# Graph attention: VectorE adds the scores of five steps in 16 instead of six, and none of its offsets comes through PSUM

**Profile.** The page is one execution under the profiler, slowest core; times in us unless marked ns, Lnnn a source line. Parts: engine busy times, 40 slices in busy tenths (PEclk is TensorE's granted clock), DMA queues, the critical chain, the costliest instruction groups (busy, mean ns, idle before and its releaser), DMA issues.

```text
span 1251.2 us, 30616 instructions
## 1 busy us (share of the span) xinstructions
PE 1193.6 (95%) x11669; PEld 1172.8 (94%) x11669; DVE 1128.3 (90%) x1866; ACT 1147.1 (92%) x2016; POOL 320.1 (26%) x495
## 2 busy tenths in 40 slices
PE   7776999999999999999999999999999999999996
PEld 6666999999999999999999999999999999999996
DVE  7699999999999999999999999999999999999433
ACT  6896899999999999999999999999999999999995
POOL 3000014132151414123150414224141413214010
PEclk9987999999999999999999999999999999999999
DMA  9872887989988896998989897988879797987221
GB/s 231 175 151 54 150 152 133 180 161 167 164 141 167 145 188 128 182 163 161 168 137 177 144 181 138 177 169 145 167 144 178 139 181 155 168 169 128 35 35 34
DMA packets 198034, 186.55 MB, mean 149 GB/s; under 512 B 138432, under 2 KB 163072, under 8 KB 197888
## 3 DMA queue, kind: packets, MB, share of 16 engines
q0 software_dynamic: 44784, 138.17, 59.1%
q1 hardware_dynamic: 153104, 46.44, 21.2%
HBM read 281.02 MB, written 4.23 MB: 228 GB/s over the span
## 4 chain that ended last, share of the span: by engine, by line
PE 56%; ACT 15%; DVE 14%; issue 10%; DMA 3%; POOL 1%; SPq 0%; ACTq 0%; DVEq 0%; POOLq 0%
PE acc L956 47%; PE mb L941 9%; ACT mb L429 6%; DVE junk L631 5%; ACT p_sb L442 4%; DVE s_sb L641 3%; DVE t_sb L713 2%; ACT s_sb L417 1%; ACT sq L448 1%; DMA s_sb<-in_adj_dram 1%; DVE sc L650 1%; ACT ob L457 1%; DVE diag L697 1%; DMA mt<-sc 1%; DMA v<-in_x_dram 1%
## 5 line engine op out<-in xcount | busy, mean ns | idle before, releaser
L956 PE MATMUL acc<-v,p_sb 128*128 128x129 f32 x8192 | 1027.6, 279 | 0.0
L956 PEld LDWEIGHTS acc<-v,p_sb 128*128 128x128 f32 x8192 | 956.7, 192 | 0.0
L631 DVE CUSTOM_DVE_ANT_0 junk<-s_sb,brow 128x2048 bf16<-128x2048 bf16 x248 | 566.1, 2283 | 0.0
L442 ACT ACTIVATE p_sb<-mb,pbias 128x512 f32<-128x512 f32 x640 | 430.8, 676 | 22.9 <-PE acc L956 17.6
L429 ACT ACTIVATE mb<-a8row,rbias 128x512 f32<-128x512 f32 x640 | 434.3, 679 | 0.0
L442 ACT ACTIVATE p_sb<-t_sb,bias 128x512 f32<-128x512 f32 x384 | 275.8, 718 | 54.1 <-DVE t_sb L713 33.1
L367 POOL DMA_DIRECT2D s_sb<-in_adj_dram x256 | 153.8, 702 | 524.8 <-PE mb L941 493.7
L941 PE MATMUL mb<-diag,s_sb 128*128 128x128 bf16 x3072 | 262.2, 220 | 23.1 <-ACT mb L429 12.0
L941 PEld LDWEIGHTS mb<-diag,s_sb 128*128 128x128 bf16 x3072 | 214.5, 98 | 38.8 <-ACT mb L429 22.9
L713 DVE SCALAR_TENSOR_TENSOR t_sb<-a8row,nb,mt 128x512 f32<-128x512 f32 x256 | 190.7, 746 | 1.4 <-ACT p_sb L442 1.4
L713 DVE SCALAR_TENSOR_TENSOR t_sb<-a8row,nb,mb 128x512 f32<-128x512 f32 x128 | 95.4, 745 | 80.7 <-PE mb L941 79.8
(11 more groups left out here) (121 smaller groups left out, 338.9 us busy)
## 6 DMA issues: line engine op xcount, KB each, us to landing
s_sb<-in_adj_dram POOLq DMA_DIRECT2D x256, 512.0 KB, 9.8
v<-in_x_dram SPq DMA_DIRECT2D x8, 512.0 KB, 7.2
a8row<-a_rows_dram SPq DMA_DIRECT2D x16, 256.0 KB, 4.7
ob<-in_x_dram POOLq DMA_DIRECT2D x15, 256.0 KB, 5.0
out_dram<-ob SPq DMA_DIRECT2D x15, 256.0 KB, 11.9
mt<-sc SPq DMA_TRANSPOSE x64, 5.3
xb<-in_x_dram SPq DMA_DIRECT2D x1, 256.0 KB, 3.0
out_dram<-ob SPq DMA_DIRECT2D x2, 128.0 KB, 1.8
```

The lines of the kernel that those rows point to most:

```text
L442: nc.scalar.activation(p_sb[:, g % 4, :], source, ACT.Exp, bias=offset).then_inc(exp_ok, 1)
L631: V.tensor_tensor_reduce(product, mask_at(item // R, r), brow[:, k * QW:(k + 1) * QW], 1.0, -1.0, ALU.mult, ALU.max, pm[:, r, k:k + 1]).th ...
L956: last = T.matmul(acc[:, c:c + DV], p_sb[:, g % 4, r * P:(r + 1) * P], v[:, col_of(g), :], start=(j == 0 and r % 2 == 0), stop=True, skip_ ...
```

**Starting point.**

| quantity | value |
|---|---|
| median of 3 runs | 1254.48 us (1252.01 to 1269.57) |
| profiled execution, its own time | 1252.99 us |
| its span | 1251.2 us |
| PE busy | 1193.6 us (95%) |
| PEld (weight loads) busy | 1172.8 us (94%) |
| ACT busy | 1147.1 us (92%) |
| DVE busy | 1128.3 us (90%) |
| POOL busy | 320.1 us (26%) |
| DMA, software queue (adjacency, x added to the output) | 59.1% of 16 engines |
| DMA, hardware queue (transposes, scores, stores) | 21.2% of 16 engines |

**Reference program.**

```python
h = relu(layernorm(x))                      # x: 8192 x 128 f32, adj: 8192 x 8192 int32
x_tan = logmap0(h)                          # arctanh(|h|) * h / |h|, row by row
wh1 = x_tan @ a[:128]
wh2 = x_tan @ a[128:]
e = leaky_relu(wh1 + wh2.T, 0.2)            # 8192 x 8192
scores = where(adj > 0, e, -9e15)
attention = softmax(scores, axis=1)
x_tan_prime = attention @ x_tan
out = x + proj(expmap0(x_tan_prime))        # 8192 x 128 f32
```

**Patch.** The two steps whose offsets went through PSUM to VectorE are dropped: one becomes a fifth transposed step for VectorE, one goes to ScalarE, so that VectorE adds the scores of steps 3, 6, 9, 12 and 15 of each 16 and ScalarE writes those of eleven into PSUM. `sc` and `mt` grow from 16 to 20 tiles of 128 columns a quarter. VectorE's order per quarter has five slots instead of six, with the scaling of the next quarter in slot 3 (after step 12) and the end of the block before spread over other slots. VectorE makes the masks of the first four row tiles, which ScalarE made before. The squares and the scaled sums of a finished block are spread over four steps of ScalarE each, and two transposes and loads are issued ahead of a store and of the addition of x.

```diff
@@ -54,15 +54,12 @@
 
 
 
-
     QRING = 6
-    D_OF_16 = (0, 3)
-    T_OF_16 = (5, 8, 11, 13)
-    V_OF_16 = D_OF_16 + T_OF_16
+    T_OF_16 = (3, 6, 9, 12, 15)
     TC = len(T_OF_16)
     MC = (SQ - TC) * P
     BANKS, LEAD, AHEAD = 5, 3, 4
-    SQUARES_AT, TANH_AT, SCALED_AT = 9, 39, 45
+    SQUARES_AT, TANH_AT, SCALED_AT = 9, 41, 49
     CONSTANTS = (0.5, 1.5)
     C_HALF, C_3HALF = range(2)
     ROOT_MAGIC = 0x5F3759DF
...
@@ -261,10 +247,12 @@
 
         def wait_mask(engine, item):
 
-            if item < NQ * R:
-                engine.wait_ge(signs_act, item + 1)
+            if item < R:
+                engine.wait_ge(signs, item // 2 + 1)
+            elif item < NQ * R:
+                engine.wait_ge(signs_act, item - R + 1)
             else:
-                engine.wait_ge(signs, (item - NQ * R) // 2 + 1)
+                engine.wait_ge(signs, (item - NQ * R) // 2 + 1 + R // 2)
 
         def wait_entries(engine, item):
             q = item // R
@@ -316,11 +304,11 @@
                     scores(b + 1)
                 transpose(b * NQ + 2)
                 transpose(b * NQ + 3)
+                if b + 1 < NB:
+                    transpose(b * NQ + 4)
                 if b > 0:
                     store(b - 1)
-                if b + 1 < NB:
-                    transpose(b * NQ + 4)
-                else:
+                if b + 1 == NB:
                     sp.dma_start(xb[:, :, :], rows(x, b)).then_inc(xb_in, 16)
             for pair in range(2):
                 sp.wait_ge(last_ok, pair + 1)
...
@@ -403,9 +390,9 @@
                 if b > 0:
                     root(b)
                 load(b * NQ + 7)
+                load(b * NQ + 8)
                 if b > 0:
                     add_x(b)
-                load(b * NQ + 8)
 
 
         @block.scalar
...
@@ -441,21 +426,18 @@
                     act.wait_ge(pv_ok, g - 3)
                 nc.scalar.activation(p_sb[:, g % 4, :], source, ACT.Exp, bias=offset).then_inc(exp_ok, 1)
 
-            def squares(done):
+            def square(done, r):
 
                 act.wait_ge(acc_out, 2 * done)
-                for r in range(R):
-                    last = nc.scalar.activation(sq[:, r, :], acc_sb[:, r, 0:D], ACT.Square,
-                                                accum_out=fs[:, 11, r:r + 1])
-                last.then_inc(sq_ok, 1)
-
-            def scaled_sums(done):
+                nc.scalar.activation(sq[:, r, :], acc_sb[:, r, 0:D], ACT.Square, accum_out=fs[:, 11, r:r + 1]
+                                     ).then_inc(sq_ok, 1)
+
+            def scaled_sum(done, r):
                 act.wait_ge(gain_ok, done)
                 if done > 1:
                     act.wait_ge(out_ok, 16 * (done - 1))
-                for r in range(R):
-                    last = nc.scalar.activation(ob[:, r, :], acc_sb[:, r, 0:D], ACT.Copy, scale=fs[:, 10, r:r + 1])
-                last.then_inc(ob_mul, 1)
+                nc.scalar.activation(ob[:, r, :], acc_sb[:, r, 0:D], ACT.Copy, scale=fs[:, 10, r:r + 1]
+                                     ).then_inc(ob_mul, 1)
 
             def tanh(done):
                 act.wait_ge(tanh_in, done)
@@ -464,14 +446,14 @@
             def act_block(b):
                 for j in range(ST):
                     g = b * ST + j
-                    if b > 0 and j == SQUARES_AT:
-                        squares(b)
+                    if b > 0 and SQUARES_AT <= j < SQUARES_AT + R:
+                        square(b, j - SQUARES_AT)
                     if b > 0 and j == TANH_AT:
                         tanh(b)
-                    if b > 0 and j == SCALED_AT:
-                        scaled_sums(b)
+                    if b > 0 and SCALED_AT <= j < SCALED_AT + R:
+                        scaled_sum(b, j - SCALED_AT)
                     exp_step(g)
-                    if g + AHEAD < NB * ST and not is_v(g + AHEAD):
+                    if g + AHEAD < NB * ST and not is_t(g + AHEAD):
                         score(g + AHEAD)
 
 
@@ -502,7 +484,7 @@
 
                         act.wait_ge(log_in, 1)
                         nc.scalar.activation(st[:, 11, :], st[:, 10, :], ACT.Ln).then_inc(log_ok, 1)
-                    if g >= 4:
+                    if g >= 8:
                         sign(g - 4)
 
             act.wait_ge(rows_ps, 1)
...
@@ -535,6 +517,16 @@
                 dve.wait_ge(dve_c, links[0])
 
             V = nc.vector
+
+            def make_mask(item):
+
+                if item >= NB * NQ * R:
+                    return
+                wait_entries(dve, item)
+                wait_entries(dve, item + 1)
+                of = mask_at(item // R, item % R, 2)
+                V.tensor_scalar(of, of, 1.0, None, ALU.min).then_inc(signs, 1)
+
             for c in range(NCH + 1):
                 cs = slice(c * CH, (c + 1) * CH)
                 if c < NCH:
@@ -565,6 +557,8 @@
                             dve.wait_ge(relu_act, (t // 4 + 1) * 3)
                             dve.wait_ge(relu_dve, t // 4 + 1)
                         last = V.bn_stats(bnu[:, t, :], vd(t))
+                    if c == NCH - 1:
+                        make_mask(0)
             link(last)
             link(V.tensor_tensor(st[:, 0, :], bnu[:, :, 1], bnu[:, :, 1], ALU.mult))
             link(V.tensor_tensor(st[:, 1, :], bnu[:, :, 4], bnu[:, :, 4], ALU.mult))
@@ -598,6 +592,7 @@
 
             link(V.tensor_tensor(st[:, 13, :], st[:, 13, :], st[:, 5, :], ALU.mult))
 
+            make_mask(2)
             dve.wait_ge(ab_ok, 1)
             V.scalar_tensor_tensor(a8[:, :], ab_ps[:, :, 0], UP, st[:, 13, :], ALU.mult, ALU.mult)
             link(V.tensor_tensor(st[:, 1, :], ab_ps[:, :, 1], st[:, 13, :], ALU.mult))
...
@@ -702,14 +687,10 @@
                 scores, t = a8row[:, b % 2 * BLK:b % 2 * BLK + BLK], t_sb[:, n % 3, :]
                 if n >= 3:
                     dve.wait_ge(exp_ok, v_at(n - 3) + 1)
-                if is_d(g):
-                    dve.wait_ge(masked, d_upto(g) + 1)
-                    offsets = bank(g)[:, :]
-                else:
-                    q, c = g // SQ, T_OF_16.index(g % 16)
-                    dve.wait_ge(mt_in[q % 2], 16 * (q // 2 + 1))
-                    offsets = mt[:, q % 2, :, :].rearrange("p (r c) k -> p r c k", c=TC)[:, :, c, :]
-                    scores, t = scores.rearrange("p (r k) -> p r k", k=P), t.rearrange("p (r k) -> p r k", k=P)
+                q, c = g // SQ, T_OF_16.index(g % 16)
+                dve.wait_ge(mt_in[q % 2], 16 * (q // 2 + 1))
+                offsets = mt[:, q % 2, :, :].rearrange("p (r c) k -> p r c k", c=TC)[:, :, c, :]
+                scores, t = scores.rearrange("p (r k) -> p r k", k=P), t.rearrange("p (r k) -> p r k", k=P)
                 V.scalar_tensor_tensor(t, scores, nb8[:, j:j + 1], offsets, ALU.max, ALU.add).then_inc(t_ok, 1)
 
             x2, y = fs[:, 2, :], fs[:, 4, :]
...
@@ -766,19 +747,19 @@
 
             def finish(b, k, slot):
 
-                if (k, slot) == (0, 1):
+                if (k, slot) == (0, 0):
                     fin_sums(b, 0)
                     fin_sums(b, 1)
-                if (k, slot) == (0, 2):
+                if (k, slot) == (0, 1):
                     fin_den(b)
-                if (k, slot) in ((1, 0), (1, 1)):
-                    fin_squares(b, slot)
-                if (k, slot) in ((1, 2), (1, 3)):
-                    fin_seed(b, slot - 2)
-                if (k, slot) == (2, 2):
+                if (k, slot) in ((0, 4), (1, 0)):
+                    fin_squares(b, k)
+                if (k, slot) in ((1, 1), (1, 2)):
+                    fin_seed(b, slot - 1)
+                if (k, slot) == (2, 1):
                     fin_norm(b)
-                if (k, slot) in ((2, 4), (2, 5)):
-                    fin_gain(b, slot - 4)
+                if (k, slot) in ((2, 3), (2, 4)):
+                    fin_gain(b, slot - 3)
 
             def dve_block(b):
 
@@ -786,8 +767,8 @@
                 dve.wait_ge(a8_in[b % 2], b // 2 * 16 + 16)
                 for k in range(NQ):
                     item = (b + 1) * (NQ * R) + R * k
-                    for slot in range(len(V_OF_16)):
-                        step(b * ST + k * SQ + V_OF_16[slot])
+                    for slot in range(len(T_OF_16)):
+                        step(b * ST + k * SQ + T_OF_16[slot])
                         if b > 0:
                             finish(b, k, slot)
                         if slot == 0:
@@ -799,14 +780,13 @@
                             make_mask(item + 2)
                             if b == 0 and k < 2:
                                 next_max(NQ * R + k)
+                            next_max(item + 2)
                         if slot == 2:
-                            next_max(item + 2)
-                        if slot == 3:
                             next_max(item + 3)
-                        if slot == 4 and k < NQ - 1:
+                        if slot == 3 and k < NQ - 1:
```

(50 more changed lines are left out.)

**Effect.** The changed kernel takes 1712.36 us in the median of four runs (1692.28 to 1753.73) against 1253.95 us in the median of four (1252.01 to 1269.57). It is slower by some 458 us.

A forecast was written before the change was run, and what follows sets the result against it. PE was taken to bound the kernel; a quarter would go from 17.7 to about 19.0 us, 60 x 1.25 = 75 us lost, less some 5 us for the first masks and last block. Forecast 1320 us, range 1262 to 1368.

The forecast's parts named there:

- the right sign: Whole kernel: slower by over 2%, chance 0.77; within 2% 0.17, faster by over 2% 0.06.
- 75 us less 5: Whole kernel: 60 quarters lose 1.25 us each, 75 us, less some 5 us for the first masks and last block.
- PE bounds the kernel before: Feature products between 400 and 1000 us: PE busy 98.9% at full clock, DVE 95.5%, ACT 94.6%; a quarter takes 17.7 us.
- by busy time the change is mild: Per quarter: PE loses an estimated 0.2 us, ACT gains some 0.6 us, DVE goes from 16.9 to 16.5 us.
- without stalls near 1240 us: Whole kernel: busy-time changes and DVE's lost 24.8 us wait for PE's offsets alone would end near 1240 us.
- The order closes a loop: DVE, scaling to first use of the transpose: about 4.1 us of work, 3 at a block's end, instead of 9 to 10.
- The transpose lands 6.3 us after the scaling: Next quarter's transpose, 16 tiles become 20: estimated 6.3 us from scaling to use; before, median 5.3 us from issue, best 4.2.
- 60 x 2.5 = 150 us: DVE's stall of 2.5 us in each of the 60 quarters that make masks; 16.5 + 2.5 gives about 19.0 us a quarter.
- the 2.2 to 3.3 us forecast: DVE's standstill waiting for the transpose, some 2.2 to 3.3 us in each of the 60 quarters that make masks.
- The strongest way to the other side: Transposes land within 5 us with 20 tiles, DVE's stall near 0.8 us, a quarter 17.5 us, kernel near 1240 us.

**Why the prediction had the right sign and a seventh of the size.**

The prediction was 1320 us, 66 us over the kernel before (its own terms, 75 us less 5, give 1324 us); the change cost 458 us. The main cause: in 47 of 64 quarters the transpose of the new order meets GpSimd's adjacency loads, both then go slowly through the same DMA engines, and VectorE, which has only 3 to 4 us of work between the scaling and the step that needs the transpose, stands still until it lands. Holding each load until the transpose has landed, with all else as changed, took the time from 1712.36 to 1316.14 us. That is 396 of the 458 us. With all else as changed but each load cut from 2048 columns to 64, it took 1314.85 us.

- **PE bounds the kernel before, and by busy time the change is mild; without stalls near 1240 us.** This held as far as it was tried. With the adjacency loads cut to 64 columns and VectorE's order altered so that 13.5 us of its work (7.1 us at a block's end) lie between scaling and use, the changed kernel took 1234.41 us, PE 99.4% busy between 600 and 800 us. Whole loads without either stall were not tried, so what the new split is worth with the full traffic stays open.

- **The order closes a loop: a mask, a sum and a maximum, 4.1 us, between scaling and use, and no lead can hide a longer landing.** This held. In the trace after, VectorE ends that work 4.1 us after the scaling and waits for the transpose in 57 of 64 quarters. Moving the scaling late in the kernel before, with nothing else changed, cost 669 us (1922.41 us in one run against 1253.40 us), so the order is enough by itself to bring on a loss of this kind.

- **The transpose lands 6.3 us after the scaling.** This is the step that failed. The estimate took the median landing of before, 5.3 us, and added 1 us for the larger transpose. The tiles were the small part: a lone transpose went from 4.2 to 4.8 us. The landing depends on what else is in flight: 4.8 us alone, 28.3 us in a quarter where six loads were in flight or issued with it, 43.7 us at worst, 9.8 us in the median. The stall came to 570 us in place of 60 x 2.5 = 150 us. Where most collisions were taken away by holding the loads, the landing was 4.9 us in the median, VectorE waited 129.0 us, and the kernel was slower than before by 62.74 us (1316.14 - 1253.40): near the 75 us that the prediction had put down for the loop alone. That nearness is in part luck. A landing of 4.8 to 4.9 us cost VectorE about 0.9 us, and 2.2 us at a block's end, not the 2.2 to 3.3 us forecast; much of the rest came from nine last quarters of blocks in which loads issued before still met the transpose, the landing took 9.0 to 9.6 us, and VectorE waited 5.0 to 5.5 us.

- **What it overlooked in the trace of before.** The median of 5.3 us mixed lone landings of 4.2 us with colliding ones of up to 9.8 us, which the 8.6 to 10.7 us that nearly all quarters had between scaling and use just covered; the prediction used the median and the best, and not the longest. It also belonged to a kernel in which VectorE ran ahead: at 472.50 us the transpose went out 3.4 us ahead of the loads. The loads are released when TensorE ends a quarter's masks. Once VectorE stalls for the transpose, ScalarE and TensorE stall behind it (463.7 and 321.2 us of waits), come level with it, and the loads are released at the moment of the scaling: 893.05 and 892.95 us. The coincidence is in the trace; that the stall itself keeps it up is a reading of these times, which no run isolates. Why the two slow one another as much as they do stays open.

- **The strongest way to the other side that it named, landings within 5 us, a stall near 0.8 us and 1240 us, did not come about.** Most lone landings were within 5 us and, inside a block, their stall near 0.9 us, but only 17 of the 64 transposes met no load; and with the median at 4.9 us, the loads held, the kernel still took 1316.14 us.

What the other parts add: putting the addition of x back ahead of the second load gave 127 us (1585.02 us in one run): in the last quarter of a block two sets of loads had come to run beside one transpose, and with the edit its landing fell from 17.1 to 43.7 us to 4.8 to 10.4 us (second to fourteenth block). Scaling earlier, with the loads whole, gave only 92 us (1620.79 us): VectorE then waited 142.2 us for transposes and 252.7 us for the loads, which the collision delays as well. The parts overlap, and their gains are not to be added up.

TensorE's granted clock, 0.989 of full in the profiled run before, was 0.866 in the changed one, with PE's busy share down from 95% to 72%. In the wait for one transpose PE was busy until 903 us at a clock of 1.00, then idle, and from 909 to 921 us it was granted 0.50 of full, the lower of its two levels (1.2 GHz). With PE on 3% of the chain that ended last, and a clock of 0.985 again once the loads were held, we read this as a consequence of the stalls; it was not isolated.

The Trainium skill, in "DMA: Bandwidth & Descriptors", section "Queues, rings and completion order", says that each DMA engine takes turns between the queues it has work for, one packet at a time. This trace agrees, in the profile's packets, from 903 to 909 us: 248 of the load queue and 248 of the transpose's. From 898 to 903 us only 60 and 100 passed, so taking turns is not all that went on.

**What to carry to other kernels.**

The landing time of a DMA can be a property of the moment more than of the transfer (here 4.8 to 43.7 us for the same one): before moving an issue, lay the issues of all queues beside one another in the timeline, and price the landing both alone and beside the others. Count the engine's own work between a DMA's source and its first use, and treat it as the reserve that hides collisions; cutting it from about 9 us to 4 or 5, and nothing else, made the kernel before 53% slower (1922.41 against 1253.40 us). Where a transfer of small packets is on the path and a large one has time to spare, try one wait that holds the large one back: here it gave 396 us, where scaling earlier gave 92.

**What the runs showed of the hardware that was not expected.**

A transpose and loads in flight together can do worse than take turns. With scaling earlier and whole loads, one transpose took 45.5 us, and between 698 and 712 us of that run the queues moved this (in all, then the transpose's queue and the loads'):

```profile
DMA packets 961, 0.57 MB, mean 40 GB/s; under 512 B 877, under 2 KB 877, under 8 KB 961
...
q1 hardware_dynamic: 870, 0.22, 80.3%
q0 software_dynamic: 91, 0.34, 54.0%
```

By the packets that passed when each was alone in the changed kernel (a transpose's 2,592 in 4 us, 290 of loads in 5 us), we estimate that these 870 transpose packets and 91 load packets would take about 1.3 and 1.6 us; they took 14 us. What makes the two slow one another so much was not found. The issue itself is held up too: the transpose instruction on SyncE's queue took 3.1 us when alone and 24.04 us when loads were in flight.
